# A graph network on one core: ScalarE in place of GpSimd for the multiplication by 1 + eps and for the squares of the second normalisation

## The chip, the core and the metric

The kernel runs on one core of a Trainium2 chip. The metric is the device time of one execution, in microseconds (us). The core has TensorE (PE, matrix products; PEld is its weight load), VectorE (DVE), ScalarE (ACT), GpSimd (POOL) and SyncE (SP, which here only issues DMAs). Each engine takes its instructions strictly in the order in which they were written and waits on semaphores for the others.

## The reference

Four graph networks run one after the other over 50,000 nodes with 128 features (`N`, `D`) and 12,500 edges (padded to 25 groups of 512). Cut to what matters:

```
h  = gcn(x)                   # 3 layers: h @ W, gather by src, segment sum by dst, relu; self loops
x1 = layernorm(x + h)
x2 = layernorm(x1 + gat(x1))  # attention over edges, 4 heads, relu, @ fc_w + fc_b
x3 = layernorm(x2 + mpn(x2))  # 4 rounds: relu(h[src] @ Wm + bm) summed by dst, @ Wu + bu, relu
z  = (1 + eps) * x3 + segment_sum(relu(x3[src] + edge_attr), dst)
y  = batchnorm(relu(batchnorm(z @ W1)) @ W2), relu
out = layernorm(x3 + y)
```

Most nodes receive no edge. Their rows need only dense products; rows that an edge touches go through the edge phases as well.

## The kernel before, in words

The program has a setup (to 55 us), one long block in which everything up to `z` is computed, a scatter of the edge rows over the node rows, the two products of the last network, and a last pass that writes `out`. The change touches only the long block, which in the profiled execution lies between 55 and 2780 us.

The long block holds two kinds of work:

- **Dense tiles.** `dense` runs over 98 tiles `k` of 512 nodes. One tile is a chain of eleven TensorE operations: transpose (`xT`), products `h1`, `h2`, `h3`, first normalisation, transpose (`x1T`), products `g0`, `g1`, `gp`, second normalisation, transpose (`x2T`), product `sp`, third normalisation, and the Gram matrix of the result (`gram`). ScalarE copies or applies relu between the products (`xc`, `h1r`, ...), VectorE adds and takes moments (`res1`, `res2`, `res3`), ScalarE takes the root (`std`), VectorE the inverse (`inv`), ScalarE scales the rows (`norm1`, `norm2`, `norm3`). A tile uses slot `u = k % UD` of its buffers, `UD` = 7: `dG`, `dT0`, `dT1`, `dX`, in the profile `dense_rows`, `dense_cols`, `dense_hidden`, `dense_x`. The load of tile `k` waits for `norm3` of tile `k - 7`, which held the same slot.
- **Edge phases.** `fetch`/`place`/`src` prepare rows by edge, then `gcn` (3 passes of 25 groups), `gat` (25 groups), `mpn` (4 rounds of 25) and `gine` (25). Each pass gathers rows by indirect DMAs that GpSimd issues, four for a group, and the first gather of a pass waits until the pass before it has been stored.

In the second normalisation of a dense tile from the 25th on (`k >= BY_SQUARES`, 24), and of every `gat` group, the rows have mean zero by construction, so the variance is the mean of the squares: `squares` writes the product of each value with itself (`sq2`, `sq`), and VectorE sums it (`mean_square`, L1016). `zeta` multiplies the finished rows by 1 + eps (L1291), and SyncE stores that to `z_nodes`. `gain` (L1295) adds a constant row; it stays on GpSimd.

Nothing is ordered by hand. Every operation is announced with `add(key, engine, us, rank, *after, ...)`. `timetable` plays the work through with these planned durations: whenever an engine is free it begins, among the operations whose predecessors are done, the one with the lowest rank. The result is a fixed list for each engine, and the program is written from these lists. Dense tiles below 39 have ranks of 2000 and more, behind all edge work; those from 39 on have ranks between the edge groups:

```
rank = 2000 + k if k < NG * 2 // 5 else GE + (k - NG * 2 // 5) * (EG + ME + EG) / (NG - NG * 2 // 5)
add((d, "load", k), "SP", 0.4, rank - 9, (d, "norm3", k - UD), lag=3.6)
```

So whoever changes an engine or a planned duration changes the lists of all engines.

Of the kernel before, what the change touches and what calls it, by code (L numbers as in the profile page):

```python
# [9 lines left out]
D = 128  # L10
# [106 lines left out]
def build(nc, a, out):  # L117
# [20 lines left out]
    with ctx:  # L138
# [563 lines left out]
        def norm_steps(phase, tag, k, rank, mask=None):  # L702
            squared = tag == 2 and phase == "dense" and k >= BY_SQUARES
            if squared:
                add((phase, "sq2", k), "POOL", 1.3, -6, (phase, "res2", k))
                add((phase, "var2", k), "DVE", 0.75, rank, (phase, "sq2", k))
            add((phase, f"std{tag}", k), "ACT", 0.3, rank, (phase, "var2" if squared else f"res{tag}", k))
            add((phase, f"inv{tag}", k), "DVE", 0.6 if mask else 0.2 if squared else 0.4, rank, (phase, f"std{tag}", k), *([mask] if mask else []))

        for k in range(NG):  # L710
# [33 lines left out]
            add((d, "zeta", k), "POOL", 1.3, -5, (d, "norm3", k))  # L744
# [87 lines left out]
        for k in range(EG):  # L832
# [30 lines left out]
            add((a_, "sq", k), "POOL", 1.3, rank, (a_, "res", k))  # L863
# [70 lines left out]
        squared_turn = {key: n + 1 for n, key in enumerate([key for key in order["POOL"] if key[1] in ("sq2", "sq")])}  # L934
# [18 lines left out]
        with ExitStack() as main:  # L953
# [11 lines left out]
            def wide(t):  # L965
                return t[:, 0:GC]
# [111 lines left out]
            zeta_turn = {key[2]: n + 1 for n, key in enumerate([key for key in order["POOL"] if key[1] == "zeta"])}  # L1078
            res3_turn = {key[2]: n + 1 for n, key in enumerate([key for key in order["DVE"] if key[0] == "src" and key[1] == "res3"])}

            with nc.Block() as block:
# [158 lines left out]
                def _(pool):  # L1240
# [40 lines left out]
                    def dense(step, k):  # L1281
                        u = k % UD
                        P, J = shape(k)
                        if step == "sq2":
                            b, n = bank["dense", "gp", k][0]
                            pool.wait_ge(S(f"drained{b}"), n)
                            squares(pool, dG[u][0:P, 0:J * D], dT1[u][0:P, 0:J * D])
                            return
                        if step == "zeta":
                            pool.wait_ge(S("normed"), turn["dense", "norm3", k])  # L1290
                            nc.gpsimd.tensor_scalar(nm(dT1[u])[0:P, 0:J, :], dX[u][0:P, 0:J, 0:D], eps1[0:P, 0:1], None,  # L1291
                                                    ALU.mult).then_inc(S("zetas"), 1)
                            return
# [17 lines left out]
                    def gat(step, k):  # L1311
# [22 lines left out]
                        elif step == "sq":  # L1334
                            b, n = bank["gat", "gp", k][0]
                            pool.wait_ge(S(f"drained{b}"), n)
                            squares(pool, wide(aD[u]), wide(aY[u]))
# [230 lines left out]
                def _(act):  # L1568
# [38 lines left out]
                    def dense(step, k):  # L1607
                        u = k % UD
                        P, J = shape(k)
                        if step == "h1r" and k >= UD:  # L1610
                            act.wait_ge(S(f"dense_out{u}"), 32 * (k // UD))
# [63 lines left out]
                    def gat(step, k):  # L1675
# [31 lines left out]
                        elif step == "head1":  # L1707
                            act.wait_ge(S("head_mean1"), k + 1)
                            nc.scalar.activation(wide(aY[u]), wide(aX[u]), ACTF.Relu, bias=cb[:, c_gat + 1:c_gat + 2]).then_inc(S("head1"), 1)
                        elif step == "std":  # L1710
# [779 lines left out]
```

## Time and profile before

| | us |
|---|---|
| median of three executions | 3456.8 (3447.75 to 3458.98) |
| profiled execution, its own time | 3454.86 |
| its span in the trace | 3453.2 |
| PE busy | 2847.5 (82%) |
| DVE busy | 2249.0 (65%) |
| ACT busy | 2178.1 (63%) |
| POOL busy | 2052.9 (59%) |

The shares are means over the whole program; no engine is busy throughout. A stretch of the program is read by itself: how long it is, what each engine does in it, and at which TensorE clock (PEclk, 1.00 is 2.4 GHz and 0.50 is 1.2 GHz).

### The profile page before, as it was taken

How to read it: one execution, taken by the hardware profiler on the slowest of the kernel's cores; microseconds unless marked ns; L12 is line 12 of the kernel's file. 1: busy time of each engine (PE TensorE's matmuls, PEld its weight loads, DVE VectorE, ACT ScalarE, POOL GpSimd, SP SyncE). 2: the span in 40 equal slices, each digit the busy share in tenths (PEclk: the TensorE clock that was granted, in tenths of full speed). 3: DMA queues.
4: the chain of work that ended last, by engine and by line, in shares of the span. 5: the costliest groups of instructions: out<-in, count | busy, mean ns of one | idle time of the engine just before them, and what ended most of it. 6: DMA issues, size and time to landing. Idle time of an engine off the chain costs nothing. (4 is left out here: it accounts for less than half of the span.)

```text
span 3453.2 us, 51064 instructions
## 1 busy us (share of the span) xinstructions
PE 2847.5 (82%) x15148; PEld 2006.1 (58%) x15148; DVE 2249.0 (65%) x6287; ACT 2178.1 (63%) x4818; POOL 2052.9 (59%) x1911
## 2 busy tenths in 40 slices
PE   3988688999777777787889999999767549999897
PEld 2766457788555555555566766666446424444465
DVE  4777465576787778768977778677786413232477
ACT  2776587766556556565677777777666314444686
POOL 2787677576755665565468687787737746370000
PEclk9999899999888888788899999999889769999999
DMA  6754876677663122221156566565648654452498
GB/s 182 218 153 129 258 224 173 194 207 203 171 186 101 51 76 69 63 68 51 53 163 191 156 188 177 169 199 172 180 133 234 191 143 142 151 184 82 148 320 273
DMA packets 669521, 554.84 MB, mean 161 GB/s; under 512 B 56824, under 2 KB 545671, under 8 KB 669106
## 3 DMA queue, kind: packets, MB, share of 16 engines
q1 hardware_dynamic: 617618, 466.55, 44.7%
q0 software_dynamic: 48000, 82.71, 9.1%
q8 instruction: 128, 2.10, 0.3%
q10 hardware_dynamic: 3632, 2.31, 0.2%
q14 instruction: 143, 1.17, 0.1%
HBM read 327.48 MB, written 233.22 MB: 162 GB/s over the span
## 5 line engine op out<-in xcount | busy, mean ns | idle before, releaser
L1056 POOL DMA_INDIRECT arena<-mpn_table,idx x400 | 431.8, 1080 | 116.9 <-issue 111.9
L1043 ACT ACTIVATE dense_x<-dense_rows,dense_shift,dense_rstd 128x128 f32<-128x128 f32 x880 | 360.1, 484 | 45.4 <-DVE dense_shift L1036 44.6
L651 PE MATMUL bank<-ident,arena 128*128 128x128 f32 x1700 | 264.5, 293 | 126.7 <-DMA arena<-mpn_table,idx 43.0
L1764 DVE TENSOR_TENSOR arena<-arena 128x512 f32<-128x512 f32 x350 | 291.5, 839 | 106.3 <-ACT arena L1579 73.0
L651 PEld LDWEIGHTS bank<-ident,arena 128*128 128x128 f32 x1700 | 208.9, 151 | 200.4 <-issue 129.4
L1573 ACT COPY arena<-bank 128x512 f32<-128x512 f32 x375 | 211.8, 582 | 152.6 <-PE bank L651 82.2
L1769 DVE TENSOR_TENSOR_SCAN arena<-arena 128x512 f32<-128x512 f32 x192 | 267.8, 1395 | 37.8 <-ACT arena L1579 20.7
L2266 ACT ACTIVATE hidden<-bank,bn 128x512 f32<-128x512 f32 x196 | 152.1, 776 | 210.5 <-PE bank L676 202.8
L663 PE MATMUL bank<-bias,ones_bf 128*128 128x512 bf16 (+1 forms) x519 | 204.4, 394 | 93.3 <-ACT dense_cols L1579 24.5
L2283 DVE BATCH_NORM_STATS2 ystat<-bank 128x6 f32<-128x512 f32 x98 | 68.3, 697 | 324.8 <-PE bank L676 324.8
L1056 POOL DMA_INDIRECT arena<-gcn_table,idx x200 | 191.6, 958 | 98.0 <-issue 65.8
L1291 POOL TENSOR_SCALAR dense_hidden<-dense_x,eps 128x512 f32<-128x512 f32 x98 | 167.4, 1709 | 104.8 <-ACT dense_x L1043 102.9
L676 PE MATMUL bank<-dense_cols,Wg 128*128 128x512 f32 x392 | 203.9, 628 | 18.5 <-ACT dense_cols L1573 13.2
L1573 ACT COPY dense_cols<-bank 128x512 f32<-128x512 f32 x294 | 167.4, 581 | 67.5 <-PE bank L651 66.1
L676 PE MATMUL bank<-hidden,V 128*128 128x512 f32 x392 | 192.8, 614 | 13.2 <-ACT hidden L2266 4.4
L1000 DVE BATCH_NORM_STATS2 dense_st<-dense_rows 128x6 f32<-128x128 f32 x880 | 191.9, 281 | 7.6
L676 PE MATMUL bank<-z_cols,V 128*128 128x512 f32 x392 | 185.8, 596 | 2.4 <-ACT z_cols L2260 2.4
L1579 ACT ACTIVATE dense_hidden<-bank,cb 128x512 f32<-128x512 f32 x196 | 133.1, 683 | 79.8 <-PE bank L676 74.1
L1769 DVE TENSOR_TENSOR_SCAN arena<-arena,bank 128x512 f32<-128x512 f32 x96 | 122.0, 1271 | 93.6 <-PE bank L651 92.9
L1579 ACT ACTIVATE arena<-bank,cb 128x512 f32<-128x512 f32 x200 | 136.1, 685 | 57.0 <-PE bank L676 52.3
L1056 POOL DMA_INDIRECT arena<-gat_table,idx_own x100 | 112.0, 1120 | 95.7 <-ACT arena L1052 69.7
L1764 DVE TENSOR_TENSOR arena<-arena,bank 128x512 f32<-128x512 f32 x225 | 147.9, 676 | 29.6 <-PE bank L668 26.6
(313 smaller groups left out, 7859.0 us busy)
## 6 DMA issues: line engine op xcount, KB each, us to landing
arena<-keep_row SPq DMA_DIRECT2D x225, 256.0 KB, 4.4
gcn_table<-arena SPq DMA_DIRECT2D x150, 256.0 KB, 3.3
mpn_table<-arena SPq DMA_DIRECT2D x150, 256.0 KB, 2.7
arena<-gcn_table SPq DMA_DIRECT2D x125, 256.0 KB, 4.2
arena<-mpn_table SPq DMA_DIRECT2D x100, 256.0 KB, 3.2
dense_rows<-in_x SPq DMA_DIRECT2D x97, 256.0 KB, 3.8
x_nodes<-dense_x SPq DMA_DIRECT2D x97, 256.0 KB, 4.1
z_nodes<-dense_hidden SPq DMA_DIRECT2D x97, 256.0 KB, 4.1
```

Source lines behind the costliest of these rows:

```text
L651: ins = nc.tensor.transpose(bank[:, j * P:(j + 1) * P], src[0:P, j, :], ident[0:P, 0:P])
L663: nc.tensor.matmul(bank[0:P, 0:J * D].rearrange("p (j d) -> p j d", j=J), ones_bf[:, 0:P], bias3[:, row, :].unsqueeze(1).to_broadcast([128 ...
L676: ins = nc.tensor.matmul(bank[:, 0:C], w, cols[:, 0:C], start=(i == 0), stop=(i == len(parts) - 1))
L1000: ins = nc.vector.bn_stats(st[:, j, :], rows_[0:P, j, :])
L1043: ins = nc.scalar.activation(to[0:P, j, :], rows_[0:P, j, :], ACTF.Identity, bias=shift[:, j:j + 1], scale=rstd[:, j:j + 1])
L1056: return nc.gpsimd.indirect_dma_start(out=to, out_offset=None, in_=frm, in_offset=bass.IndirectOffsetOnAxis(ap=index, axis=0))
L1291: nc.gpsimd.tensor_scalar(nm(dT1[u])[0:P, 0:J, :], dX[u][0:P, 0:J, 0:D], eps1[0:P, 0:1], None, ALU.mult).then_inc(S("zetas"), 1)
L1573: nc.scalar.copy(to, psum[b][:, 0:to.shape[1]]).then_inc(S(f"drained{b}"), 1)
L1579: nc.scalar.activation(to, psum[b][:, 0:to.shape[1]], ACTF.Relu, bias=bias).then_inc(S(f"drained{b}"), 1)
L1764: return nc.vector.tensor_tensor(out_, in0, in1, op)
L1769: return nc.vector.tensor_tensor_scan(summed(to), d0, d1, start, op0, op1)
L2266: ins = nc.scalar.activation((h0, h1)[c][u][:, 0:C], psum[b][:, 0:C], ACTF.Relu, bias=bn[:, b_t1 + c:b_t1 + c + 1], scale=bn[:, b_s1 + c:b ...
```

## The change

`squares` becomes an ACTIVATE with the function Square on ScalarE, and `zeta` an ACTIVATE Copy with `eps1` as scale. These are 98 `zeta`, 74 `sq2` and 25 `sq`, 197 operations. In the planner they move from POOL (1.3) to ACT (0.6). The two dense ones also lose their low ranks (-6 and -5) and get the rank of their tile.

```diff
-                add((phase, "sq2", k), "POOL", 1.3, -6, (phase, "res2", k))
+                add((phase, "sq2", k), "ACT", 0.6, rank, (phase, "res2", k))
...
-            add((d, "zeta", k), "POOL", 1.3, -5, (d, "norm3", k))
+            add((d, "zeta", k), "ACT", 0.6, rank, (d, "norm3", k))
...
-            add((a_, "sq", k), "POOL", 1.3, rank, (a_, "res", k))
+            add((a_, "sq", k), "ACT", 0.6, rank, (a_, "res", k))
...
-            def squares(pool, rows_, to):
+            def squares(rows_, to):
 
-                nc.gpsimd.tensor_tensor(to, rows_, rows_, ALU.mult).then_inc(S("squared"), 1)
+                nc.scalar.activation(to, rows_, ACTF.Square).then_inc(S("squared"), 1)
...
-                            nc.gpsimd.tensor_scalar(nm(dT1[u])[0:P, 0:J, :], dX[u][0:P, 0:J, 0:D], eps1[0:P, 0:1], None,
-                                                    ALU.mult).then_inc(S("zetas"), 1)
+                            nc.scalar.activation(nm(dT1[u])[0:P, 0:J, :], dX[u][0:P, 0:J, 0:D], ACTF.Copy,
+                                                 scale=eps1[0:P, 0:1]).then_inc(S("zetas"), 1)
```

The lists change on every engine. On TensorE the same 1078 dense operations (98 tiles of 11) stand in other places between the edge groups. Counted in its list:

| dense TensorE operations | before | changed |
|---|---|---|
| ahead of the second pass of `gcn` | 199 | 174 |
| in passes two and three of `gcn` | 195 | 172 |
| in `gat` | 155 | 178 |
| in rounds one to three of `mpn` | 396 (137, 130, 129) | 289 (97, 91, 101) |
| in round four of `mpn` | 85 | 119 |
| in `gine` | 48 | 68 |
| behind the last edge operation | 0 | 78 |

On GpSimd, where the last rows of `node_slot` are looked up for `found` (the lookups end the first stage; the gathers from `gcn_table` begin the second pass of `gcn`), the list before is:

```order
L1056 DMA found<-node_slot,src_i 128x2 x4
L1295 TENSOR_TENSOR dense_hidden<-dense_x,c_all 128x512
L1056 DMA found<-node_slot,src_i 128x2 x20
L1291 TENSOR_SCALAR dense_hidden<-dense_x,eps 128x512
L1056 DMA found<-node_slot,src_i 128x2 x12
L1295 TENSOR_TENSOR dense_hidden<-dense_x,c_all 128x512
L1056 DMA found<-node_slot,src_i 128x2 x4
L1291 TENSOR_SCALAR dense_hidden<-dense_x,eps 128x512
L1056 DMA arena<-gcn_table,idx 128x128 x4
```

And now, in the changed kernel (L1285 is what was L1295):

```order
L1056 DMA found<-node_slot,src_i 128x2 x28
L1285 TENSOR_TENSOR dense_hidden<-dense_x,c_all 128x512
L1056 DMA found<-node_slot,src_i 128x2 x24
L1285 TENSOR_TENSOR dense_hidden<-dense_x,c_all 128x512
L1056 DMA found<-node_slot,src_i 128x2 x16
L1285 TENSOR_TENSOR dense_hidden<-dense_x,c_all 128x512
L1056 DMA arena<-gcn_table,idx 128x128 x8
```

The multiplications by 1 + eps are gone between the lookups: 14 stood ahead of the last lookup before and none now, and 12 additions of `gain` stand there in place of 15.

At the end of the long block, TensorE's list before ended with the edge groups of `gine` (`arena`; L1548 is their Gram matrix, L1565 closes the block). With buffer numbers:

```order
L651 MATMUL bank4<-ident,arena 128x128 x4
L657 MATMUL bank0<-ident,arena 128x128 x4
L651 MATMUL bank2<-ident,arena 128x128 x4
L1548 MATMUL bank7<-arena 128x129 x4
L657 MATMUL bank1<-ident,arena 128x128 x4
L1548 MATMUL bank7<-arena 128x129 x4
L1565 MATMUL bank7<-zeros,ident 128x129
```

Now the last Gram matrix of an edge group (L1534) is followed by dense tiles:

```order
L1534 MATMUL bank7<-arena 128x129 x4
L1410 MATMUL bank7<-dense_x3 128x129 x4
L651 MATMUL bank6<-ident,dense_rows3 128x128 x4
L676 MATMUL bank3<-dense_cols3,W0 128x512
L676 MATMUL bank2<-dense_hidden3,W1 128x512
L663 MATMUL bank0<-bias3,ones_bf 128x512
L668 MATMUL bank0<-W2,dense_cols3 128x128 x4
L651 MATMUL bank1<-ident,dense_x3 128x128 x4
L676 MATMUL bank5<-dense_cols3,Wg 128x512
L676 MATMUL bank4<-dense_cols3,Wg 128x512
```

The eight tiles whose Gram matrix (L1410) comes behind the last edge group are 45, 52, 59, 66, 73, 80, 87 and 94: all of slot 3, the first of them with only `gram` left, the other seven whole. SyncE's list of the changed kernel shows their loads (L1090) between the stores of the rows and of `z`:

```order
L1096 DMA x3_nodes<-dense_x3 512x1x128
L1090 DMA dense_rows3<-in_x 128x512
L1093 DMA z_nodes<-dense_hidden3 128x512
L1096 DMA x3_nodes<-dense_x3 512x1x128
L1090 DMA dense_rows3<-in_x 128x512
L1093 DMA z_nodes<-dense_hidden3 128x512
```

Before, the tiles of slot 3 were spread over `mpn` and `gine`, and the last dense operation of any slot stood ahead of the Gram matrix of the 13th of the 25 groups of `gine`. ScalarE's list holds 49 table loads before and 49 now.

## Rows read from the trace of the kernel before

**Rows 1.** Busy time of each engine (number of instructions) in seven stretches of the program

```profile
core 0: us, PE busy (x) PEld busy (x) DVE busy (x) ACT busy (x) POOL busy (x), PEclk, DMA share, GB/s
55.00:683.00 628.00, 530.69 (x3248) 400.07 (x3248) 386.25 (x1599) 444.49 (x1097) 462.82 (x456) 0.96 0.69 194
683.00:1074.00 391.00, 328.50 (x2089) 268.30 (x2089) 287.64 (x988) 234.09 (x598) 249.77 (x244) 0.91 0.64 181
1074.00:1754.00 680.00, 544.04 (x2616) 380.74 (x2615) 524.51 (x921) 425.08 (x794) 404.59 (x343) 0.86 0.22 64
1754.00:2364.00 610.00, 555.81 (x3383) 415.56 (x3382) 444.80 (x1163) 452.51 (x1017) 469.82 (x409) 0.99 0.63 184
2364.00:2588.00 224.00, 163.88 (x860) 113.85 (x859) 177.98 (x564) 155.44 (x365) 138.63 (x123) 0.91 0.53 154
2588.00:2695.00 107.00, 81.53 (x554) 66.89 (x555) 74.56 (x213) 75.45 (x201) 83.14 (x78) 0.95 0.81 230
2695.00:2780.00 85.00, 46.72 (x215) 37.58 (x213) 33.80 (x38) 23.50 (x64) 45.93 (x46) 0.64 0.56 157
```

**Rows 2.** Timeline of GpSimd (start, duration), 654 to 683 us

```profile
654.14 0.96 POOL L1056 DMA_INDIRECT found<-node_slot,src_i  x1 [0.30 <-issue]
...
682.48 1.01 POOL L1056 DMA_INDIRECT arena<-gcn_table,idx  x1 [11.96 <-issue]
```

**Rows 3.** ScalarE and GpSimd groups: count, busy us, mean ns, idle before

```profile
L1043 ACT ACTIVATE dense_x<-dense_rows,dense_shift,dense_rstd 128x128 f32<-128x128 f32 x872 | 356.9, 484 | 45.4 <-DVE dense_shift L1036 44.6 <-PE bank L1424 0.2
...
L1573 ACT COPY dense_cols<-bank 128x512 f32<-128x512 f32 x291 | 166.2, 583 | 67.5 <-PE bank L651 66.1 <-issue 0.2
...
L1291 POOL TENSOR_SCALAR dense_hidden<-dense_x,eps 128x512 f32<-128x512 f32 x97 | 165.9, 1711 | 104.8 <-ACT dense_x L1043 102.9
...
L1579 ACT ACTIVATE dense_cols<-bank,cb 128x512 f32<-128x512 f32 x194 | 132.1, 684 | 44.3 <-PE bank L676 42.8
...
L1022 ACT ACTIVATE dense_std<-dense_mv,std_eps 128x4 f32<-128x4 f32 x291 | 84.1, 295 | 56.8 <-DVE dense_mv L1005 32.2 <-DVE dense_mv L1016 23.9
...
L1022 ACT ACT_TABLE_LOAD x24 | 30.8, 1283 | 0.4
...
L1706 ACT ACTIVATE arena<-arena,cb 128x512 f32<-128x512 f32 x25 | 18.0, 719 | 20.1 <-POOL arena L1342 20.1
```

**Rows 4.** Timeline of VectorE and GpSimd, 1247 to 1252 us

```profile
1247.05 1.05 POOL L1010 TENSOR_TENSOR dense_hidden<-dense_rows 128x512 f32<-128x512 f32 x1
...
1248.14 0.69 DVE L1016 TENSOR_REDUCE dense_mv<-dense_hidden 128x4 f32<-128x512 f32 x1 [3.47 <-POOL dense_hidden L1010]
...
1249.12 3.01 DVE L1034 TENSOR_TENSOR dense_rstd<-dense_rstd,nmask 128x4 f32<-128x4 f32 x1
...
1250.84 1.26 POOL L1345 TENSOR_TENSOR arena<-arena 128x512 f32<-128x512 f32 x1
```

**Rows 5.** Timeline of VectorE, 671 to 673 us

```profile
671.16 0.68 DVE L1764 TENSOR_TENSOR dense_rows<-dense_x,bank 128x512 f32<-128x512 f32 x1
671.87 0.87 DVE L1000 BATCH_NORM_STATS2 dense_st<-dense_rows 128x6 f32<-128x128 f32 x4
672.89 0.38 DVE L1005 BATCH_NORM_AGGREGATE dense_mv<-dense_st 128x2 f32<-128x6 f32 x4
```

**Rows 6.** Timeline of TensorE early in the program

```profile
65.24 1.05 PE L668 MATMUL bank<-W,dense_cols 128*128 128x128 f32 x8
...
70.07 1.88 PE L676 MATMUL bank<-dense_cols,W 128*128 128x512 f32 x4
...
74.19 0.60 PE L651 MATMUL bank<-ident,dense_x 128*128 128x128 f32 x4
```

**Rows 7.** Timeline of TensorE, late, at a lower granted clock

```profile
2769.49 1.09 PE L657 MATMUL bank<-ident,arena 128*128 128x128 f32 x4 [1.47 <-DVE arena L1769]
...
2818.61 3.78 PE L676 MATMUL bank<-z_cols,V 128*128 128x512 f32 x4 [0.68 <-ACT z_cols L2260]
```

**Rows 8.** DMA issues: KB each, median us to landing

```profile
dense_rows<-in_x SPq DMA_DIRECT2D x97, 256.0 KB, 3.8
```

More of the change, by code:

```diff
@@ L933, in build @@
         turn.update({key: n + 1 for n, key in enumerate(src_norms)})
-        squared_turn = {key: n + 1 for n, key in enumerate([key for key in order["POOL"] if key[1] in ("sq2", "sq")])}
+        squared_turn = {key: n + 1 for n, key in enumerate([key for key in order["ACT"] if key[1] in ("sq2", "sq")])}
         for phase, step, engine in (("mpn", "sum", "DVE"), ("mpn", "shift", "DVE"), ("mpn", "state", "DVE"), ("gcn", "res", "DVE")):
@@ L1077, in build @@
                     gain_turn[phase, key[2]] = n + 1
-            zeta_turn = {key[2]: n + 1 for n, key in enumerate([key for key in order["POOL"] if key[1] == "zeta"])}
+            zeta_turn = {key[2]: n + 1 for n, key in enumerate([key for key in order["ACT"] if key[1] == "zeta"])}
             res3_turn = {key[2]: n + 1 for n, key in enumerate([key for key in order["DVE"] if key[0] == "src" and key[1] == "res3"])}
@@ L1283, in dense @@
                         P, J = shape(k)
[L1284 to L1290, printed above, removed]
-                            nc.gpsimd.tensor_scalar(nm(dT1[u])[0:P, 0:J, :], dX[u][0:P, 0:J, 0:D], eps1[0:P, 0:1], None,
-                                                    ALU.mult).then_inc(S("zetas"), 1)
-                            return
                         pool.wait_ge(S("normed"), turn["dense", "norm2", k])
@@ L1609, in dense @@
                         P, J = shape(k)
+                        if step == "sq2":
+                            b, n = bank["dense", "gp", k][0]
+                            act.wait_ge(S(f"drained{b}"), n)
+                            squares(dG[u][0:P, 0:J * D], dT1[u][0:P, 0:J * D])
+                            return
+                        if step == "zeta":
+                            act.wait_ge(S("normed"), turn["dense", "norm3", k])
+                            nc.scalar.activation(nm(dT1[u])[0:P, 0:J, :], dX[u][0:P, 0:J, 0:D], ACTF.Copy,
+                                                 scale=eps1[0:P, 0:1]).then_inc(S("zetas"), 1)
+                            return
                         if step == "h1r" and k >= UD:
@@ L1709, in gat @@
                             nc.scalar.activation(wide(aY[u]), wide(aX[u]), ACTF.Relu, bias=cb[:, c_gat + 1:c_gat + 2]).then_inc(S("head1"), 1)
+                        elif step == "sq":
+                            b, n = bank["gat", "gp", k][0]
+                            act.wait_ge(S(f"drained{b}"), n)
+                            squares(wide(aD[u]), wide(aY[u]))
                         elif step == "std":
```

4 lines of the change are left out of this document (removed).

## The prediction, on record before the changed kernel was run

> **What bounds the kernel now.** I read the stretches of the long block first, because a share over the whole program says nothing of a stage. Then the timeline of GpSimd where the first stage ends, then the costs of single operations, and last the order of the changed program, which the front shows.
>
> In the first stage (55 to 683 us) GpSimd issues 400 indirect DMAs for fetching, placing and looking up. The last lookup is issued at 654.14, the first gather of the second `gcn` pass at 682.48 [rows 2]. GpSimd is busy 463 of 628 us, and each of its DMAs has a further 0.30 us of issue before it, so its stream has little room [rows 1, 2]; TensorE is busy 531. In `gcn` passes two and three (391 us) TensorE is busy 84%, in `gat` (680 us) 80%, with VectorE at 77%: there latency and order decide as much as an engine. In rounds one to three of `mpn` (610 us) TensorE is busy 556 us, 91%, and GpSimd 470 plus 300 gathers times 0.30, 560. Both are the bound. Round four (224 us) has VectorE at 79% and TensorE at 73% [rows 1]. In `gine` the dense tiles run out at 2695, and the last 85 us belong to the edge groups alone: TensorE is busy 47 of them, ScalarE 24, at a granted clock of 0.64 [rows 1].
>
> So ScalarE, at 1811 of 2725 us over these stretches [rows 1], is the engine with the most room, and to give it work looks harmless. But the change goes into a planner, and what the planner puts at the end of the block matters more than the operations.
>
> **The operations themselves.** GpSimd loses 98 multiplications of 1.71 us [rows 3] and 99 squares of about 1.05 us [rows 4], 272 us together. ScalarE gains them. It has no such form now. The nearest rows are a copy of the same size from PSUM, 583 ns, and an activation from one buffer to another with a pointer operand, 719 ns [rows 3]; these are the bounds. I take 0.72 for `zeta`, which has a pointer as scale, and 0.60 for the square: 98 x 0.72 + 99 x 0.60 = 130 us. Spread over 2725 us that lifts ScalarE from 66% to 71%, and in rounds one to three it falls nevertheless, because fewer tiles lie there. I cost it at nothing by itself; if the cover were gone it would be the whole 130.
>
> GpSimd's operations also hold VectorE up. A product of 128x4 elements, which has nothing to do, took 3.01 us from 1249.12, to 1252.13. GpSimd's operation on two buffers, begun at 1250.84, ended at 1252.10 [rows 4]. Each removed GpSimd operation that falls on such a VectorE operation can give back at most its own length; but VectorE is not the longest engine in the stages that shrink. I put no term of its own in the sum, and let it count in the lower bounds of `gat` and `mpn`.
> The Trainium skill (SBUF — State Buffer, Who interferes with whom) says that a VectorE instruction with two SBUF inputs and a GpSimd instruction that reads SBUF take a common port in turn, one fully blocked until the other ends. The trace agrees, with the 3.01 us above. If all 272 us removed had been such blocking on the path, the page's rule would take 272 us off the time, where my sum takes none.
>
> **What the order does, stage by stage.** A dense tile costs TensorE at full clock: three transposes of 0.60, `h1` and `h2` at 0.94 (half of 1.88), `g0` and `g1` 1.88, `h3` and `sp` 1.05 plus 0.2 for the bias, `gp` twice 1.05 plus 0.2: 10.4 us [rows 6], and with the Gram matrix (two transposes' worth, an estimate) 11.5, or 1.05 us for each of eleven operations.
> - First stage: 14 multiplications leave GpSimd's stream ahead of the last lookup, 14 x 1.71 = 24 us. Behind the last lookup 27 us pass until the gather (655.10 to 682.48) [rows 2]; with 25 fewer dense operations ahead, TensorE is less behind, and I take 9 of them off. **-33** (-45 to -15).
> - `gcn` two and three: 23 fewer dense operations, 24 us of TensorE at 84% use: **-20** (-35 to -5).
> - `gat`: 23 more, 24 us, of which the idle 136 us of TensorE can take all. The square's 1.05 us plus GpSimd's queue leaves the chain of each group, 0.6 us on ScalarE enters: **-10** (-45 to +15).
> - `mpn` one to three: 107 fewer dense operations, 112 us of TensorE: 556 - 112 = 444. GpSimd: 560 less 36 tiles' worth of 1.71 + 1.05, 99 us, = 461. At the present 91% that would be some 505 us for 610. I take **-95** (-130 to -40), since the beginning of a round waits for stores that do not shrink.
> - Round four: 34 more, 36 us, on 60 idle: **+12** (0 to +36).
> - `gine`: 20 more, 21 us, on the 85 us in which TensorE is idle 38: **+5** (-5 to +20).
> Together -141.
>
> **The tail.** Behind the last edge group the changed program has seven whole dense tiles, all in slot 3. The load of each waits for `norm3` of the one before, because it overwrites its rows. So they don't overlap: each costs its full latency. One tile, load to `norm3`:
> - the load, 3.8 us [rows 8];
> - TensorE without the Gram matrix, 10.4 us at full clock [rows 6]. At the low clock four transposes take 1.09 and two products of 512 columns 3.78, 1.8 to 2 times as long [rows 7]: 20.3 us;
> - ScalarE: three copies of 0.583, three relus of 0.684 (the fourth lies beside `g1`), three roots of 0.295, three normalisations of four rows (356.9 us for 872, 0.41 each, 1.64) and the square: 1.75 + 2.05 + 0.89 + 4.92 + 0.60 = 10.2 us [rows 3];
> - VectorE: `res1` and `res3` 2.11 us each (671.16 to 673.27) [rows 5], `res2` 0.68 and the sum of squares 0.69 [rows 4, 5]: 5.6 us, and an estimated 1 us for inverses and shifts;
> - some 26 changes of engine at 0.04 us (1248.10 to 1248.14) [rows 4]: 1.0 us.
> That makes 32.0 us at full clock and 41.9 at the low one; times seven, 224 or 293 us. In the last 85 us before, TensorE was busy 55% and was granted 0.64 [rows 1]. In the tail it would be busy 11.5 of 32, a third. So the clock is nearer the low one, and I take 39 us a tile: **+273**. `zeta` and both stores lie beside the next load.
>
> **Sum.** -141 + 273 = +132. Against the profiled span of 3453.2 that is 3585; the execution's own time lies 1.7 us above its span and the median another 1.9 above that: **3589 us**, 3.8% slower.
>
> **The rivals.**
> - *The forecast* (0.82): the stages shrink and a serial tail more than takes it back.
> - *Faster, because the tail overlaps* (0.05). If the seven tiles ran as densely as in the `mpn` rounds, they would cost TensorE's 11.5 us each, 80 us: -141 + 80 = -61, 3396 us. It decides at 141 / 7 = 20 us a tile: below that the change gains. For it speaks that seven slots exist and that all engines are free there. Against it speaks the written order, in which all seven loads go to `dense_rows3`, each behind the store of the tile before.
> - *The tail comes, the gain does not* (0.09). ScalarE's new operations stand in its list at the planned place and hold back copies behind them; what TensorE gives up in the rounds is then only waited for. The stages keep their length: +273, 3730 us. For it: ScalarE's waits for TensorE are already long at L1573, 67.5 us [rows 3]. Against: in rounds one to three ScalarE is busy 452 of 610 and loses ten tiles' work of about 10 us each for 36 us of new operations.
> - *The tables* (0.01). Were Square in a set of its own, each of 99 squares would bring two loads of 1.28 us [rows 3], 254 us of ScalarE, with the tail about 3840. The changed list holds 49 table loads as the old one does, so I all but rule it out.
> The Trainium skill (ScalarE: Activation LUTs, Table sets: the hidden batching unit) says that functions are loaded in named sets and that a function outside the active set costs a load first; that is the rule behind this rival, and only the count of loads in the list decides it.
> - *It balances* (0.03): full clock in the tail and the largest gains, 3440 to 3467.
>
> **How the numbers follow.** 0.3% of 3456.8, 10 us, is about what a measurement of this kernel can tell. The range takes the tail from 224 to 293 and the stages' ends not all at once: 3520 to 3670. The near end of that is a tail at full clock with stages at -165. The far end is a low-clock tail with stages at -80. Both rivals on the far sides lie outside with less than 0.2 together. Faster 0.05 (the overlapping tail), same 0.02, slower 0.93.
>
> **What the profile would show.** Right: from the last Gram matrix of an edge group a stretch of 220 to 295 us in which all engines are busy a third or less, with `dense_rows` loaded seven times, 32 to 42 us apart. The first gather of the second `gcn` pass comes at about 650, rounds one to three of `mpn` take some 515 us, GpSimd's busy time falls by about 270 us. VectorE's two-input operations take less. Wrong: a tail under 140 us, or `mpn` rounds as long as before. What would most easily make the number wrong is the sum of the stages, in which order and latency count and of which I have only shares.

## The result, and the profile of the changed kernel

The changed kernel takes 3600.8 us (median of four runs, 3599.4 to 3602.6), the kernel before 3453.9 beside it: a ratio of 1.043, with a 95% interval of 1.041 to 1.045. It is slower by 147 us. The profiled execution took 3601.5 us and its span is 3599.8, against 3453.2.

The head of the page of the changed kernel: engines' busy time, and the span in 40 slices of 90 us:

```profile
PE 2884.5 (80%) x15148; PEld 2021.0 (56%) x15148; DVE 2185.6 (61%) x6287; ACT 2296.9 (64%) x5015; POOL 1776.2 (49%) x1714
...
PE   4987788997678787878898899877755539999897
...
DVE  4776555667867787677676767788731112333378
ACT  2775676766466776766787777778742214444587
POOL 3777677565535544452767675744700027371000
PEclk9999899999789898888999999989975559999999
```

The shares of the page mislead in both directions. GpSimd lost 277 us of work, ScalarE gained 119, VectorE lost 63, and no engine became a bound. The slices show where the time is: three of them, from 2610 to 2880 us, in which VectorE is busy one to three tenths, ScalarE two to four, GpSimd next to nothing, and TensorE half the time, at a granted clock of 0.7, 0.5 and 0.5.

The same stretches as in [rows 1], in the changed kernel, with the new one at the end:

```profile
core 0: us, PE busy (x) PEld busy (x) DVE busy (x) ACT busy (x) POOL busy (x), PEclk, DMA share, GB/s
55.00:661.00 606.00, 509.10 (x3065) 385.78 (x3065) 365.09 (x1497) 426.43 (x1047) 434.48 (x438) 0.94 0.69 197
661.00:1037.00 376.00, 310.79 (x2008) 254.35 (x2006) 279.25 (x967) 233.66 (x585) 209.44 (x215) 0.91 0.64 186
1037.00:1722.00 685.00, 546.48 (x2730) 385.18 (x2730) 510.47 (x986) 474.32 (x898) 333.86 (x292) 0.88 0.23 68
1722.00:2239.00 517.00, 463.30 (x2774) 344.45 (x2775) 355.34 (x907) 394.91 (x857) 360.63 (x326) 0.98 0.68 200
2239.00:2480.00 241.00, 185.73 (x1058) 135.50 (x1056) 197.44 (x661) 194.85 (x458) 123.04 (x111) 0.92 0.54 157
2480.00:2641.00 161.00, 128.70 (x874) 104.48 (x874) 114.42 (x286) 124.69 (x321) 108.91 (x109) 0.96 0.81 237
2641.00:2930.00 289.00, 146.03 (x451) 89.50 (x451) 43.93 (x182) 80.19 (x170) 8.25 (x7) 0.57 0.07 21
```

The last row is the tail. The edge groups end at 2637.4 us, the dense tiles at 2929.3, 291.9 us later (forecast: 220 to 295). SyncE's DMA queue shows how the tail is made (start, duration); these are all the loads of tiles in it:

```profile
2641.87 0.62 SPq L1090 DMA_DIRECT2D dense_rows<-in_x  x1
...
2682.23 0.63 SPq L1090 DMA_DIRECT2D dense_rows<-in_x  x1
...
2723.92 0.33 SPq L1090 DMA_DIRECT2D dense_rows<-in_x  x1
...
2765.57 0.63 SPq L1090 DMA_DIRECT2D dense_rows<-in_x  x1
...
2806.06 0.63 SPq L1090 DMA_DIRECT2D dense_rows<-in_x  x1
...
2845.96 0.33 SPq L1090 DMA_DIRECT2D dense_rows<-in_x  x1
...
2887.63 0.63 SPq L1090 DMA_DIRECT2D dense_rows<-in_x  x1
```

Seven loads, 40 to 42 us apart: one tile starts when the one before is done. Inside one of them, pieces of the timeline of all engines (start, duration, what ended the wait before):

```profile
2685.60 1.11 PE L651 MATMUL bank<-ident,dense_rows 128*128 128x128 f32 x4 [1.83 <-DMA dense_rows<-in_x]
...
2687.49 2.05 PE L676 MATMUL bank<-dense_cols,W 128*128 128x512 f32 x2 [0.77 <-ACT dense_cols L1559]
...
2702.30 3.75 PE L676 MATMUL bank<-dense_cols,Wg 128*128 128x512 f32 x4 [0.77 <-ACT dense_cols L1559]
...
2710.90 0.69 DVE L1764 TENSOR_TENSOR dense_rows<-dense_x,bank 128x512 f32<-128x512 f32 x1 [12.34 <-PE bank L668]
2711.62 0.63 ACT L1010 ACTIVATE dense_hidden<-dense_rows 128x512 f32<-128x512 f32 x1 [4.85 <-DVE dense_rows L1764]
2712.29 0.69 DVE L1016 TENSOR_REDUCE dense_mv<-dense_hidden 128x4 f32<-128x512 f32 x1 [0.70 <-ACT dense_hidden L1010]
...
2722.25 1.65 ACT L1043 ACTIVATE dense_x<-dense_rows,dense_shift,dense_rstd 128x128 f32<-128x128 f32 x4 [0.64 <-DVE dense_shift L1036]
...
2723.93 0.72 ACT L1603 ACTIVATE dense_hidden<-dense_x,eps 128x512 f32<-128x512 f32 x1
```

Every engine waits for another one, nothing overlaps, and the load at 2723.92 follows the third normalisation by 0.02 us. The `zeta` of the tile (2723.93) lies beside that load, as forecast.

Last the groups that answer to [rows 3, 4]: count, busy us, mean ns, idle before.

```profile
L1603 ACT ACTIVATE dense_hidden<-dense_x,eps 128x512 f32<-128x512 f32 x97 | 69.9, 721 | 1.8
...
L1010 ACT ACTIVATE dense_hidden<-dense_rows 128x512 f32<-128x512 f32 x73 | 45.6, 625 | 33.9 <-DVE dense_rows L1764 33.9
...
L1036 DVE SCALAR_TENSOR_TENSOR dense_shift<-dense_mv,dense_rstd 128x4 f32<-128x4 f32 x218 | 39.8, 182 | 7.5
...
L1022 ACT ACT_TABLE_LOAD x24 | 30.8, 1283 | 0.4
```

`zeta` takes 721 ns on ScalarE (1711 before, [rows 3]), the square 625 (the one of [rows 4] took 1050, the mean of all 73 before is 1090). The table loads are unchanged. The small VectorE operation with two inputs in SBUF (L1036, 128x4) fell to a mean of 182 ns. In the kernel before it was 302:

```profile
L1036 DVE SCALAR_TENSOR_TENSOR dense_shift<-dense_mv,dense_rstd 128x4 f32<-128x4 f32 x218 | 65.9, 302 | 7.5
```

Whether fewer GpSimd operations or the new order did that is taken up with the experiments.

The Trainium skill (ScalarE: Activation LUTs, What ACT_TABLE_LOAD costs) gives an activation with immediate operands 186 ns plus 0.833 ns for each element of a row, and about 93 ns more for each pointer operand. Worked out from the page, an estimate, that is 612 ns for the square and 706 for `zeta`; measured are 625 and 721, and each table load takes the page's 1283 ns here.

The lengths of all stages, of this and of every later kernel, are taken between the starts of the first gather of each pass; "gine" ends with the last Gram matrix of an edge group and "tail" with the last one of a dense tile. In us, from one profiled execution of each kernel:

| kernel | first | gcn 2+3 | gat | mpn 1-3 | mpn 4 | gine | tail | rest | span |
|---|---|---|---|---|---|---|---|---|---|
| before | 627.5 | 391.5 | 680.1 | 609.5 | 224.3 | 191.0 | 0 | 674.2 | 3453.2 |
| changed | 606.8 | 375.3 | 685.0 | 517.2 | 241.1 | 157.0 | 291.9 | 670.5 | 3599.8 |
| forecast of the difference | -33 | -20 | -10 | -95 | +12 | +5 | +273 | 0 | +132 |
| measured difference | -20.7 | -16.2 | +4.9 | -92.3 | +16.8 | -34.0 | +291.9 | -3.7 | +146.6 |

### The profile page after: what moved, and what is told of

Read it like the earlier page. It is cut to its first block and busy times, and to the rows that moved or that the text cites. A ratio compares the mean times of both kernels' runs of the same rounds, so it can differ in the third digit from the quotient of the medians.

```text
span 3599.8 us, 51062 instructions
## 1 busy us (share of the span) xinstructions
PE 2884.5 (80%) x15148; PEld 2021.0 (56%) x15148; DVE 2185.6 (61%) x6287; ACT 2296.9 (64%) x5015; POOL 1776.2 (49%) x1714
## 5 line engine op out<-in xcount | busy, mean ns | idle before, releaser
L1285 POOL TENSOR_TENSOR dense_hidden<-dense_x,c_all 128x512 f32<-128x512 f32 x98 | 119.6, 1222 | 499.8 <-ACT dense_x L1052 463.6
L651 PE MATMUL bank<-ident,arena 128*128 128x128 f32 x1700 | 256.5, 289 | 125.3 <-DMA arena<-mpn_table,idx 43.9
L1764 DVE TENSOR_TENSOR arena<-arena 128x512 f32<-128x512 f32 x350 | 278.4, 803 | 98.8 <-ACT arena L1565 57.1
L1769 DVE TENSOR_TENSOR_SCAN arena<-arena 128x512 f32<-128x512 f32 x192 | 253.0, 1318 | 55.6 <-ACT arena L1692 31.3
L1559 ACT COPY dense_cols<-bank 128x512 f32<-128x512 f32 (+1 forms) x294 | 168.3, 583 | 108.6 <-PE bank L651 106.7
L676 PE MATMUL bank<-dense_cols,Wg 128*128 128x512 f32 (+1 forms) x392 | 215.0, 658 | 22.0 <-ACT dense_cols L1559 10.7
L651 PE MATMUL bank<-ident,dense_x 128*128 128x128 f32 x784 | 132.9, 301 | 113.1 <-ACT dense_x L1043 57.6
L1565 ACT ACTIVATE dense_hidden<-bank,cb 128x512 f32<-128x512 f32 x196 | 133.5, 684 | 89.8 <-PE bank L676 87.3
L651 PEld LDWEIGHTS bank<-ident,dense_x 128*128 128x128 f32 x784 | 100.1, 155 | 151.0 <-issue 119.2
L1565 ACT ACTIVATE dense_cols<-bank,cb 128x512 f32<-128x512 f32 x196 | 133.4, 684 | 67.5 <-PE bank L676 66.2
L663 PEld LDWEIGHTS bank<-bias,ones_bf 128*128 128x128 bf16 (+1 forms) x519 | 52.8, 102 | 218.1 <-issue 134.7
```

Source lines behind the costliest of these rows:

```text
L651: ins = nc.tensor.transpose(bank[:, j * P:(j + 1) * P], src[0:P, j, :], ident[0:P, 0:P])
L663: nc.tensor.matmul(bank[0:P, 0:J * D].rearrange("p (j d) -> p j d", j=J), ones_bf[:, 0:P], bias3[:, row, :].unsqueeze(1).to_broadcast([128 ...
L676: ins = nc.tensor.matmul(bank[:, 0:C], w, cols[:, 0:C], start=(i == 0), stop=(i == len(parts) - 1))
L1559: nc.scalar.copy(to, psum[b][:, 0:to.shape[1]]).then_inc(S(f"drained{b}"), 1)
L1565: nc.scalar.activation(to, psum[b][:, 0:to.shape[1]], ACTF.Relu, bias=bias).then_inc(S(f"drained{b}"), 1)
L1764: return nc.vector.tensor_tensor(out_, in0, in1, op)
```

## The experiments

My theory: two separate things lie in this change. The operations, moved as such, gain something. The lists planned for them shorten the stages further but leave a serial tail, because one slot's tiles were never served. The rivals: ScalarE's new work is itself what costs (then a kernel with the new work in the old lists is slow), or the tail is only the visible end of work that has to be done somewhere (then taking it away gains nothing).

Eleven kernels were run in three sets, each beside the kernel before (3446.6, 3447.2 and 3450.7 us). All times are medians, all ratios are to the kernel before.

### The tail alone: three tiles get another rank

```
-rank = "dense", 2000 + k if k < NG * 2 // 5 else GE + (k - NG * 2 // 5) * (EG + ME + EG) / ...
+rank = "dense", 2000 + k if k < 36 else GE + max(0, k - NG * 2 // 5) * (EG + ME + EG) / ...
```

Tiles 36 to 38 get the rank of tile 39. The operations are those of the changed kernel.

> The changed kernel, but the tiles 36, 37 and 38 get the rank of tile 39 in place of 2036 to 2038. The planner then leaves no dense operation behind the last edge group (78 before). Theory (the loss is the serial tail of one slot): the tail of 287 us goes, and its 78 operations cost some 35 us in gat, round four and gine: 3350 us (3310 to 3390), faster than both kernels. Rival (the new work on ScalarE is what costs, and the tail only shows it): between 3450 and 3600.

Measured: 3383.9 us (3375.4 to 3387.3), ratio 0.981 (0.979 to 0.983), at the upper end of the expectation. The tail is gone, 291.9 us. The span is 214 shorter than the changed kernel's, so 78 us were paid elsewhere: `gat` is 714.8 instead of 685.0 (26 dense operations more in its list), round four 268.8 instead of 241.1 (31 more), `gine` 177.3 instead of 157.0 (13 more). In `gine` both ends fall together. The window of `gine`:

```profile
2538.00:2716.00 178.00, 148.59 (x967) 122.72 (x967) 118.50 (x321) 137.73 (x354) 111.72 (x111) 0.92 0.76 221
```

TensorE is busy 148.6 of 178 us in `gine`. The 78 dense operations that had stood behind the edge groups cost 78 us between edge work, 1.0 us each or 11 us a tile, against 41 a tile at the end.

To see whether any shift of ranks would do, one more tile was moved:

```
-rank = "dense", 2000 + k if k < 36 else ...
+rank = "dense", 2000 + k if k < 35 else ...
```

> As the first, but with the rank of tile 39 for the tiles 35 to 38, one tile more. The planner then leaves 81 operations of eight tiles of slot 6 behind the last edge group. Theory: the tail is back with 41 us for each of its seven whole tiles, and the time is that of the changed kernel, 3600 us (3570 to 3630). Rival (raising these ranks helps in itself, by keeping dense work flowing): as without the tail, 3350 to 3400.

Measured: 3602.6 us (3595.7 to 3608.7), ratio 1.045 (1.043 to 1.047). Tile 38 and its neighbours don't matter by themselves; what counts is whether the plan leaves a slot behind. Here slot 6 is left, and its seven loads are 40 to 42 us apart again; the first and the last:

```profile
2645.69 0.63 SPq L1090 DMA_DIRECT2D dense_rows<-in_x  x1
...
2893.14 0.35 SPq L1090 DMA_DIRECT2D dense_rows<-in_x  x1
```

### The operations alone, and the lists alone

Two kernels separate the two halves. In the first the lists are planned as before the change and only then the squares and `zeta` are taken over to ScalarE's list, at their planned times. In the second the lists are planned as in the changed kernel and the operations are taken back to GpSimd.

```
         order, bank = timetable(work, BANKS)
+        moved = [key for key in order["POOL"] if key[1] in ("sq2", "sq", "zeta")]
+        order["POOL"] = [key for key in order["POOL"] if key not in moved]
+        order["ACT"] = sorted(order["ACT"] + moved, key=lambda key: timetable.start[key])
```

(the second with POOL and ACT exchanged).

> The lists are planned as before the change, and only then the squares and multiplications are put into ScalarE's list, each at its planned time. So the operations move and the order of TensorE, VectorE and the DMAs stays. Theory (the order makes the loss, the operations themselves give a little): 3430 us (3400 to 3455), from GpSimd's streams in the first stage and in gine. Rival (the operations on ScalarE cost by holding back the copies behind them): 3480 or more.

Measured: 3412.6 us (3403.2 to 3424.1), ratio 0.991 (0.989 to 0.993). The operations by themselves gain 34 us, more than the 17 that stood as the likeliest. So ScalarE's added 130 us cost nothing that the shorter GpSimd operations don't give back. The gain does not come from where the expectation had it: the first stage is 4 us shorter and `gine` 1 us longer; `gat` is 14 shorter, rounds one to three 21 and round four 9.

> The reverse: the lists are planned as in the changed kernel, and the squares and multiplications are then put back on GpSimd at their planned times. Theory: the tail is there and costs a little more for each tile (1.05 us for a square in place of 0.6), and GpSimd is loaded again in the mpn rounds and gine: 3640 us (3605 to 3700). Rival (ScalarE's load makes the loss): near 3454.

Measured: 3767.8 us (3764.1 to 3772.4), ratio 1.093 (1.091 to 1.095). This missed by 68 us beyond the end of the range. The tail is the same, 293.7 us. The other stages are longer than in the changed kernel: first stage and `gcn` by 29, `gat` by 37, rounds one to three by 67, round four and `gine` by 32. Three groups of this kernel show waits that have grown (its lines are shifted by 5):

```profile
L1015 POOL TENSOR_TENSOR dense_hidden<-dense_rows 128x512 f32<-128x512 f32 x73 | 77.0, 1056 | 211.2 <-DVE dense_rows L1769 210.6
...
L1021 DVE TENSOR_REDUCE dense_mv<-dense_hidden 128x4 f32<-128x512 f32 x73 | 49.5, 678 | 120.1 <-POOL dense_hidden L1015 120.0
...
L1296 POOL TENSOR_SCALAR dense_hidden<-dense_x,eps 128x512 f32<-128x512 f32 x97 | 165.1, 1702 | 204.9 <-ACT dense_x L1048 202.5
```

GpSimd now waits 211 us for rows to square and 205 for rows to multiply, and VectorE 120 for the squares, where in the kernel before GpSimd waited 55 us for the first and 105 for the second [rows 3]. A list places an operation where its planned engine would have been ready for it. GpSimd executes in order, so a square that stands too early can hold back the gathers behind it. That reading fits the waits; no run puts a price on it alone.

The four corners, in us:

| | squares and `zeta` on GpSimd | on ScalarE |
|---|---|---|
| lists planned for GpSimd | 3447 | 3413 |
| lists planned for ScalarE | 3768 | 3601 |

In the old lists the operations are worth 34 us, in the new ones 167. The two halves are not independent, so the 34 must not be read as "the gain of the engine" in general.

The kernel with the old lists also splits the changed kernel's differences, stage by stage. In us, from the profiled executions (that of the old lists is the fastest of its four, 3403.2, 9 us below their median):

| | first | gcn 2+3 | gat | mpn 1-3 | mpn 4 | gine | tail |
|---|---|---|---|---|---|---|---|
| operations on ScalarE, lists as before | -4.0 | +0.3 | -14.2 | -21.1 | -8.9 | +1.2 | 0 |
| then the new lists | -16.7 | -16.5 | +19.1 | -71.3 | +25.7 | -35.2 | +291.9 |

In the old lists L1036 (L1041 there) has a mean of 234 ns, in the new lists with GpSimd's operations kept 210, in the changed kernel 182, against 302 before. So the operations and the order each shortened it.

### Each operation alone

```
-add((phase, "sq2", k), "ACT", 0.6, rank, (phase, "res2", k))     # and "sq" of gat
+add((phase, "sq2", k), "POOL", 1.3, -6, (phase, "res2", k))
```

Only `zeta` on ScalarE:

> Only the multiplication by 1 + eps goes to ScalarE, the squares stay on GpSimd. The planner leaves 7 operations of one tile behind the last edge group. Theory: a tail of some 25 us, GpSimd's streams in the first stage and in gine relieved: 3420 us (3380 to 3450). Rival (zeta's 0.7 us on ScalarE is what costs in the changed kernel): 3500 or more.

Measured: 3374.5 us (3369.1 to 3375.8), ratio 0.978 (0.975 to 0.980), faster than the range by 6 us and than its middle value by 46. The first stage is 17 us shorter than before, `gcn` 14, `gat` 20 and rounds one to three 53; `gine`, where the expectation looked for a gain, is only 2 us shorter. The lists leave one tile unfinished, 27.6 us.

Only the squares on ScalarE (`zeta` back to GpSimd in the same way):

> Only the squares, dense and gat, go to ScalarE; the multiplication by 1 + eps stays on GpSimd. No tail in the plan. Theory: rounds one to three of mpn have 339 dense operations in place of 396, round four 135 in place of 85, the first stage as before: 3430 us (3390 to 3455). Rival (the squares on ScalarE are what costs): 3500 or more.

Measured: 3393.9 us (3393.1 to 3409.9), ratio 0.985 (0.982 to 0.988), near the lower end. Each half, with the lists planned for it, gains (73 and 53 us), neither leaves a long tail, and together they lose 147. The tail is a property of one set of lists, not of either operation.

### The ranks alone

The changed operations get back the low ranks that they had on GpSimd, so that they stand in front of other ScalarE work.

```
-add((phase, "sq2", k), "ACT", 0.6, rank, (phase, "res2", k))
+add((phase, "sq2", k), "ACT", 0.6, -6, (phase, "res2", k))
-add((d, "zeta", k), "ACT", 0.6, rank, (d, "norm3", k))
+add((d, "zeta", k), "ACT", 0.6, -5, (d, "norm3", k))
```

> The changed kernel with the old low ranks, -6 for sq2 and -5 for zeta, now on ScalarE. The planner leaves no tail. Theory: no tail, gains of the stages kept: 3350 us (3310 to 3400). Rival (urgent squares on ScalarE hold back the edge groups' copies): 3450 or more.

Measured: 3372.8 us (3370.2 to 3385.3), ratio 0.979 (0.975 to 0.982), inside the range. No tail again, with the same operations on the same engines as in the changed kernel. `gat` is 662.2 here, and rounds one to three 552.5.

### The clock in the tail

TensorE's granted clock is 0.57 in the tail. Its operations there take about twice their early length: a transpose 1.11 us (0.60 in [rows 6]), two products of 512 columns 2.05 (half of 1.88). How much of a tile's 41 us is the clock? First attempt: eight products of zeros behind every TensorE operation of the tail, added into columns of the Gram bank that nobody reads.

```
+                        if i > edges_end and step not in ("g0",):
+                            for _ in range(8):
+                                nc.tensor.matmul(pGram[:, 392:512], ident[:, :], zeros[:, 0:120], ...)
```

> The changed kernel with eight additional products of zeros after each of TensorE's operations behind the last edge group, added to an unused part of a bank, so that TensorE stays busy and the granted clock should stay high there. Theory (part of the 41 us a tile is the low clock): the tail falls from 41 to 33 or 36 us a tile, 3555 us (3535 to 3590), if the additional products do not delay more than they give. Rival (the tail is loads and hand-overs, the clock does not matter): 3600 to 3620.

Measured: 3608.9 us (3599.3 to 3615.6), ratio 1.047 (1.044 to 1.049). That lies in the range of the rival, but it does not speak for the rival, because the added products delayed the chain: the tail is 298.7 us. The clock did rise:

```profile
2640.00:2930.00 290.00, 229.65 (x1544) 209.87 (x1542) 44.01 (x183) 78.64 (x167) 8.25 (x7) 0.88 0.06 19
...
2682.30 1.94 PE L1554 MATMUL bank<-zeros,ident 128*128 128x120 f32 x16
...
2684.08 1.03 PE L676 MATMUL bank<-dense_hidden,W 128*128 128x512 f32 x2
```

But the added products take 1.94 us, and most waits for a copy or relu in which they stand are shorter (0.77 to 0.93 us in the changed kernel). They delay the chain by at least what the clock gives back. So the second attempt puts them only where TensorE waits long: 16 behind `h3` and `sp`, 14 behind `gp`, 6 behind the Gram matrix, one or two elsewhere.

```
+                    between = {"xT": 1, "h1": 2, "h2": 2, "h3": 16, "x1T": 1, "g1": 1, "gp": 14,
+                               "x2T": 1, "sp": 16, "gram": 6}
```

> The changed kernel with additional products of zeros only where TensorE waits long in the tail: 16 behind h3 and behind sp, 14 behind gp, 6 behind the Gram matrix, one or two elsewhere. With eight behind each operation the clock had stood at 0.88 in the tail, but the 1.8 us of such a group is longer than the 0.8 us that TensorE waits for a copy. Theory (about 8 us of a tile's 41 are the low clock): 33 to 36 us a tile, 3555 us (3535 to 3575). Rival (the clock does not matter to the tail): 3595 or more.

Measured: 3552.5 us (3545.1 to 3560.3), ratio 1.030 (1.027 to 1.033), as expected. The window of the tail, the load of its second tile, and the same two operations of that tile as shown above of the changed kernel:

```profile
2637.00:2880.00 243.00, 187.76 (x1293) 156.84 (x1291) 46.07 (x190) 79.22 (x168) 8.36 (x8) 0.96 0.07 22
...
2666.56 0.63 SPq L1090 DMA_DIRECT2D dense_rows<-in_x  x1
...
2669.89 0.66 PE L651 MATMUL bank<-ident,dense_rows 128*128 128x128 f32 x4 [1.38 <-DMA dense_rows<-in_x]
...
2683.91 1.95 PE L676 MATMUL bank<-dense_cols,Wg 128*128 128x512 f32 x4 [0.55 <-ACT dense_cols L1565]
...
2700.47 0.33 SPq L1090 DMA_DIRECT2D dense_rows<-in_x  x1
```

At a granted clock of 0.96 a tile takes 33.9 us (2666.56 to 2700.47) instead of 41.7 (2682.23 to 2723.92), and the tail 243.3 instead of 291.9. So 48 of the 292 us of the tail are the low clock. The other 243 are the tiles in series, and they alone are still more than the stages gain.

### Can the better lists be had without the tail?

The lists of the `zeta`-only kernel, with tiles 36 to 38 moved up as above and the later ranks multiplied by 0.9:

```
+rank = "dense", 2000 + k if k < 36 else GE + max(0, k - NG * 2 // 5) * 0.9 * (EG + ME + EG) / ...
```

> Only the multiplication by 1 + eps on ScalarE, the rank of tile 39 for the tiles 36 to 38, and the ranks of the later tiles times 0.9, so that more dense work lies in gat (221 operations in place of 185) and less in gine (18 in place of 98), with no tail. Theory (TensorE's idle time in gat takes dense work for little): 3345 us (3320 to 3370), below the 3374 of the multiplication alone. Rival (gat grows by what is put there): 3374 or more.

Measured: 3424.8 us (3412.4 to 3437.5), ratio 0.993 (0.990 to 0.995), 55 us beyond the range. There is no tail, but `gat` is 713.0 against 660.0 in the `zeta`-only kernel and round four 261.7 against 224.8. The rival holds: `gat` grows by what is put there. And `gine` is left alone at its end:

```profile
2642.00:2749.00 107.00, 62.27 (x282) 50.63 (x282) 44.65 (x51) 32.09 (x87) 59.13 (x61) 0.64 0.64 181
```

The factor 0.9 pulls too much forward: the dense tiles run out at 2641.6 and the edge groups need 107 us more, at a clock of 0.64. The price was paid earlier, 53 us in `gat` and 37 in round four; `gine` itself is 166.6, against 189.4 in the `zeta`-only kernel, for 80 fewer dense operations. Without the factor:

> As the run before, but with the ranks of the later tiles unscaled: 201 dense operations in gat, 59 in gine, no tail (7 operations with the multiplication alone). Theory: the last tile's 28 us behind the edge groups go, 3355 us (3335 to 3375). Rival: 3374 or more.

Measured: 3367.2 us (3358.4 to 3381.4), ratio 0.977 (0.973 to 0.980), inside the range. But it did not come as the expectation said. Against the `zeta`-only kernel the tail's 28 us went and `gine` fell by 27, to 162.9, while `gat` grew by 38, to 698.4, and round four by 18. With 41 more dense operations than under the factor `gine` is no longer, so what was taken out of it there bought nothing. It is the fastest of all by its median. Against the kernels with low ranks (3372.8) and with `zeta` alone (3374.5) the intervals overlap, so which of the three is fastest stays open. All three beat the kernel before by about 2%, and the changed kernel by more than 6%.

## Why the prediction was right, and where not

The forecast was 3589 us and "slower"; measured are 3600.8. The mechanism, a serial tail that more than takes the stages' gain back, is as predicted, and the first experiment shows it: three ranks changed and the same operations kept give 3383.9. The range of 3520 to 3670 held. Three of the steps for the stages failed: `gine`, `gat` and the cause given for the first stage. By its own steps:

- **The tail**, +273 forecast, +291.9 measured. Seven tiles in slot 3 are shown by the seven loads. A tile costs 41 us and not 39; the remaining 5 us are the end of tile 45. The working was close term by term, for the tile from 2682.23: load 3.4 us (3.8 forecast), TensorE 19.7 (10.4 at full clock, 20.3 at the low one), ScalarE 10.0 (10.2), VectorE 6.7 (6.6), and 2.1 us for changes of engine (1.0). The step that was mis-sized is the choice between the two clocks: I took 39 of 32.0 to 41.9 because the edge groups alone had been granted 0.64 [rows 1]. The tail was granted 0.57, almost the low level. The price at full clock, 32.0 us, was near too: the second attempt at it took 33.9 at a clock of 0.96.
- **Rounds one to three**, -95 forecast, -92.3 measured. TensorE is busy 463 us, 92 fewer (I had worked out 112 fewer), GpSimd 109 fewer. With its 300 gathers times 0.30 GpSimd has 451, so both are again near 90% of the stage, 517 us. By the kernel with the old lists 21 of the 92 us come from the operations alone.
- **gcn two and three**, -20 forecast, -16.2 measured; **round four**, +12 forecast, +16.8 measured: both within their bounds. By the kernel with the old lists the first comes from the new lists alone, and round four has two parts, -8.9 from the operations and +25.7 from the lists with 34 more dense operations.
- **First stage**, -33 forecast, -20.7 measured. The last lookup is issued at 627.9, 26 us earlier than at 654.14 [rows 2] (24 forecast). That number held, but not its cause: in the kernel with the old lists the same 14 multiplications are gone ahead of the last lookup, and it is issued at 645.8, only 8 us earlier. GpSimd's busy time up to there fell by 25 us and its waits grew by 16. The other 18 us came with the new order. And the gap to the first gather of the next pass, from which I took 9 us, grew from 28 to 34. GpSimd of the changed kernel there, and SyncE's last store of the first pass, of the changed kernel and of the one before:

```profile
627.86 0.94 POOL L1056 DMA_INDIRECT found<-node_slot,src_i  x1 [0.30 <-issue]
657.07 1.18 POOL L1285 TENSOR_TENSOR dense_hidden<-dense_x,c_all 128x512 f32<-128x512 f32 x1 [28.26 <-ACT dense_x L1043]
661.78 0.96 POOL L1056 DMA_INDIRECT arena<-gcn_table,idx  x1 [3.53 <-issue]
```

```profile
658.43 0.36 SPq L1172 DMA_DIRECT2D gcn_table<-arena  x1
```

```profile
677.41 0.37 SPq L1172 DMA_DIRECT2D gcn_table<-arena  x1
```

  The gather follows that store by 3.4 us (5.1 before). The lookups became faster by 26 us, and the groups behind them only by 19. A faster GpSimd stream ran ahead of a chain that other engines set. I had treated the gap as TensorE's backlog; that is what failed.
- **gat**, -10 forecast, +4.9 measured, inside the bounds but of the other sign. The square's part held: the operations alone give -14.2. What failed is that I let TensorE's idle 136 us take the 23 added dense operations for nothing: the new lists cost 19.1 us in this stage, and 23 operations are 24 us of TensorE. Five of the kernels with the squares and `zeta` on ScalarE differ in their lists alone. In us, with the dense operations that TensorE's list has in `gat`:

| | old lists | low ranks | changed | four tiles moved | three tiles moved |
|---|---|---|---|---|---|
| dense operations in `gat` | 155 | 167 | 178 | 195 | 204 |
| length of `gat` | 665.9 | 662.2 | 685.0 | 691.2 | 714.8 |

  From end to end that is 49 us for 49 operations, near the price of 1.05 us that each has on TensorE. Idle time of TensorE in a chain of waits was not free room. The number of operations is not all: with `zeta` alone on ScalarE the stage takes 660.0 us with 185 of them, 698.4 with 201 and 713.0 with 221.
- **gine**, +5 forecast, -34.0 measured, outside its bounds of -5 to +20. This is the term that was wrong in sign and size. I costed it by TensorE's dense operations on idle time. In the new lists its bound is GpSimd's stream of 100 gathers. Four windows, each from the first to the last of those gathers. The kernel before, and the one with the old lists and the operations on ScalarE:

```profile
2588.00:2755.00 167.00, 113.87 (x699) 92.88 (x700) 98.48 (x240) 92.06 (x246) 129.08 (x123) 0.84 0.77 219
```

```profile
2540.00:2705.00 165.00, 113.71 (x692) 92.31 (x692) 93.73 (x240) 99.04 (x258) 106.61 (x107) 0.84 0.77 221
```

  The new lists with the operations on GpSimd, and the changed kernel:

```profile
2623.00:2781.00 158.00, 117.84 (x748) 95.97 (x748) 100.41 (x247) 96.68 (x255) 128.75 (x123) 0.88 0.79 226
```

```profile
2480.00:2616.00 136.00, 111.08 (x745) 89.59 (x746) 97.43 (x246) 105.27 (x269) 106.39 (x107) 0.96 0.88 259
```

  In the new lists, busy 129 us plus 100 gathers times the 0.30 us of issue is 159 of 158, and with the operations gone from GpSimd 106 plus 30 is 136 of 136: the stream lost 22 us of other operations and became 22 us shorter. In the old lists it was 159 of 167, but there the same removal leaves a window of 165 us, with GpSimd short of work. It waits 29 us of them for the rows that ScalarE scales in the second normalisation (7 before); the group of that kernel in this window:

```profile
L1290 POOL TENSOR_TENSOR dense_hidden<-dense_x,c_all 128x512 f32<-128x512 f32 (+1 forms) x7 | 8.4, 1201 | 28.8 <-ACT dense_x L1057 28.8
```

  So the new order and the relieved stream were needed together. The 0.30 us stood in [rows 2], and I used them for the first stage and the `mpn` rounds but not here.
- **The operations at no cost of their own.** Supported: in the old lists they gain 34 us although ScalarE takes up 130. The prices were 0.72 and 0.60 us in the forecast and are 0.721 and 0.625. GpSimd's busy time fell by 277 us (270 forecast).
- **The tables** are excluded: 49 loads before, 49 after.
- **The tail overlaps** is refuted by the loads; **the gain doesn't come** is refuted by -141.5 us over the six stages; **it balances** is refuted by a tail of 292 us at a clock of 0.57. The sum of the stages is almost exactly the forecast's -141, but by luck: `gine` was 39 us better, `gat` 15 and the first stage 12 worse.

What stays open: why `gat` with `zeta` alone on ScalarE takes 660.0 us with more dense operations in it than the changed kernel has, and how much of the time VectorE's shorter waits for GpSimd give. The mean of L1036 fell by 120 ns over 218 operations, 26 us of VectorE's time; with the order kept it fell by 68 ns, 15 us, but no run shows how much of that lay on the path.
The Trainium skill (SBUF — State Buffer, Who interferes with whom) gives the rule for that blocking, a common read port for VectorE's second SBUF input and GpSimd. The fall from 302 to 234 ns with the order kept agrees with it. That it would be worth all the 272 us removed is not borne out: in the old lists the gain is 34.

## What to carry to other kernels

When a planner writes the order, moving an operation is a change of the whole order. Look in the new order for what stands behind the last work of every other kind, and price it by its full latency, per tile and at the low clock, before counting what any engine saves. To judge such a change, time it with the old lists and with a small change of the ranks as well: here one choice of ranks made the same operations 4.3% slower, and another 2% faster. For an engine that issues a stream of DMAs, its busy time plus the issue time of each is the number to compare with the stage's length; if the two are equal the stream is the bound, and if they are only near, as in `gine` before, relieving it may only uncover another wait.

## What the runs showed of the hardware

- In a chain without overlap TensorE was granted 0.57 while busy half of the time (146 of 289 us); 188 us busy of 243, with products of zeros in its long waits, were granted 0.96, and each tile took 33.9 us instead of 41.7. Adding work to TensorE made the program 48 us faster. Eight such products behind nearly every operation, in short waits too, raised the clock to 0.88 and gained nothing.
- An activation without a pointer operand that reads and writes SBUF, 128x512 in f32, took 625 ns, one with a pointer scale 721, and GpSimd's forms 1090 (1050 in [rows 4]) and 1711 [rows 3].
- GpSimd's gathers ran without a pause for 136 us (106 busy and 0.30 of issue each) beside DMA engines busy 88% of the time.
